# Cross attention: split keys and queries stored to DRAM and read back as pairs of heads with three terms on 96 rows, projected two sequences ahead

**Profiler page.** How to read it: one execution, slowest core, us unless ns; L and a number is a source line. 1 busy time by engine, 2 the same in 40 slices (tenths; PEclk the granted TensorE clock), 3 DMA queues, 4 the chain that set the end, 5 groups by cost and what they waited for, 6 DMA issues and landing times. The chain is left out here.

```text
span 1440.6 us, 28228 instructions
## 1 busy us (share of the span) xinstructions
PE 1236.0 (86%) x9675; PEld 975.2 (68%) x9675; DVE 1035.1 (72%) x3450; ACT 584.2 (41%) x1106; POOL 662.0 (46%) x526
## 2 busy tenths in 40 slices
PE   4877888888767999999999999999999945799993
PEld 2454555555445777787787887878878734699992
DVE  6989879877955787888888888788888742344441
ACT  2323323322213455455554555545555422344441
POOL 1444454454463453543645536455364541344442
PEclk9989888888996999999999999999999977899997
DMA  4999910000001022121122221222112248754444
GB/s 132 197 191 200 198 43 1 0 1 1 1 0 36 12 71 72 59 71 47 52 82 67 80 63 44 79 67 80 62 46 68 69 141 299 214 78 79 78 68 113
DMA packets 83106, 117.50 MB, mean 82 GB/s; under 512 B 9098, under 2 KB 70487, under 8 KB 82903
## 3 DMA queue, kind: packets, MB, share of 16 engines
q1 hardware_dynamic: 62454, 94.06, 24.4%
q0 software_dynamic: 12304, 14.10, 6.1%
q10 hardware_dynamic: 8208, 7.53, 1.9%
HBM read 81.53 MB, written 64.09 MB: 101 GB/s over the span
## 5 line engine op out<-in xcount | busy, mean ns | idle before, releaser
L1318 DVE CUSTOM_DVE_ANT_0 scored<-psum_c,bias_row 100x362 f32<-100x362 f32 x512 | 261.0, 530 | 75.4 <-issue 72.1
L1148 ACT ACTIVATE probs<-psum_c 121x800 f32<-121x800 f32 (+1 forms) x192 | 161.1, 839 | 81.7 <-PE psum_c L988 80.2
L962 PE MATMUL psum_c<-keys,qb_hi 128*100 128x362 f32 x512 | 174.7, 370 | 13.2 <-DVE row_max L1318 10.6
L289 PE MATMUL psum_m<-u_t,w_in 128*128 128x400 f32 x320 | 143.5, 580 | 36.6 <-DVE acc L528 34.9
L1982 POOL DMA_INDIRECT acc_scratch<-y,x x57 | 88.0, 1543 | 144.3 <-DMA acc_scratch<-y,x 110.5
L1236 POOL TENSOR_TENSOR rstd_c<-var_eps_c,neg_half_c 100x1 f32<-100x1 f32 x32 | 17.9, 560 | 280.6 <-DVE var_eps_c L1278 280.6
L985 PE MATMUL psum_c<-shift,shift_w 116*121 116x400 f32 (+1 forms) x384 | 140.6, 366 | 0.7 <-DVE shift L1327 0.7
L987 PE MATMUL psum_c<-qb_hi,keys 128*121 128x400 f32 (+1 forms) x384 | 133.4, 347 | 0.0
L988 PE MATMUL psum_c<-qb_lo,keys 128*121 128x400 f32 (+1 forms) x384 | 132.4, 345 | 0.0
L1229 POOL TENSOR_TENSOR qb_hi<-q_hi,block 128x800 fp32r<-128x800 f32 x64 | 97.6, 1548 | 65.9 <-DVE q_lo L1305 65.9
L962 PEld LDWEIGHTS psum_c<-keys,qb_hi 128*100 128x100 f32 x512 | 82.6, 167 | 56.0 <-DVE row_max L1318 42.3
(11 more groups left out here) (224 smaller groups left out, 3125.6 us busy)
## 6 DMA issues: line engine op xcount, KB each, us to landing
slot_scratch<-in_empty SPq DMA_DIRECT2D x3, 8643.0 KB, 96.6
w_f<-split_scratch SPq DMA_DIRECT2D x8, 2048.0 KB, 17.8
ctx_raw<-in_ctx_t SPq DMA_DIRECT2D x32, 361.0 KB, 4.5
ws_raw<-in_w SPq DMA_DIRECT2D x16, 512.0 KB, 5.9
split_scratch<-ws_hi SPq DMA_DIRECT2D x16, 512.0 KB, 2.8
split_scratch<-ws_lo SPq DMA_DIRECT2D x16, 512.0 KB, 4.4
x<-slot_scratch ACTq DMA_DIRECT2D x57, 129.0 KB, 2.5
x_res<-in_x SPq DMA_DIRECT2D x8, 400.0 KB
```

Of the source, the lines that this page charges most:

```text
L289: last = pe.matmul(proj(k), w_in[:, d, cols:cols + P], u_t[:, d, :], start=d == 0, stop=d == KD - 1)
L962: pe.matmul(psum[0:L, KV + (h + 1) % 2, 0:CP], qb_hi[p][:, g, j * L:(j + 1) * L], keys[p][:, g, :], start=True, stop=True).then_inc(pe_max, 1)
L1148: act.activation(probs[pr][0:rows, c, :].rearrange("p (a b) -> p a b", a=2), psum[0:rows, SCORE + 2 * (i % 2):SCORE + 2 * (i % 2) + 2, 0:H ...
L1318: dve.tensor_tensor_reduce(out=scored[h % 2][:], in0=psum[0:L, KV + (h + 1) % 2, 0:CP], in1=bias_row[:], scale=1.0, scalar=-3e38, op0=ALU. ...
```

**Old kernel.**

| | us |
|---|---|
| median of 3 runs | 1441.01 (1438.25 to 1441.96) |
| the profiled execution, own time | 1442.37 |
| span of its trace | 1440.6 |
| PE, DVE, ACT, POOL busy, whole span | 1236.0, 1035.1, 584.2, 662.0 |
| in 840 to 940 us, within the attention: PE, DVE, ACT, POOL busy | 93.92, 82.57, 52.24, 53.70 |
| in the same 100 us: share of the DMA engines, granted clock | 0.19, 0.98 |

**Task.**

```python
def _L0_xattn_ref(queries, keys, values, mask, Wq, Wk, Wv, Wo):
    q = jnp.einsum('bsd,hdk->bhsk', queries, Wq)      # 32 x 16 x 100 x 16
    k = jnp.einsum('bsd,hdk->bhsk', keys, Wk)         # 32 x 16 x 361 x 16
    v = jnp.einsum('bsd,hdk->bhsk', values, Wv)
    attn = jnp.einsum('bhsk,bhtk->bhst', q, k) / jnp.sqrt(jnp.asarray(DK, q.dtype))
    attn = jnp.where(mask == 0, -jnp.inf, attn)
    p = jax.nn.softmax(attn, axis=-1)
    o = jnp.einsum('bhst,bhtk->bhsk', p, v)
    o = o.transpose(0, 2, 1, 3).reshape(queries.shape[0], queries.shape[1], -1)
    return jnp.einsum('bsd,ed->bse', o, Wo)

x = x + _L0_attn_ref(_layernorm(x), ...)                 # Mamba-2
x = x + _L0_xattn_ref(_layernorm(x), ctx_1024, ctx_1024, mask, Wq, Wk, Wv, Wo)
x = x + _L0_ffn_ref(_layernorm(x), Wg, W1, W2)           # experts
```

**Modification.** The projected keys and queries are split on all 128 lanes at once, into `k_hi`, `k_lo`, `q_hi` and `q_lo`. SyncE stores the four pieces to DRAM and loads them back into `keys` and `queries`, laid out by pairs of heads: 32 rows (two heads of 16 features) for each of three terms, high by high, low by high, high by low, on 96 rows; the two heads of a pair stand in columns of their own and the rest of `queries` stays zero. A score tile takes two products of 256 columns, each a pair of heads with all three terms, and one shift product of 400 columns, now the last; it lies in the bank as two runs of 200 columns. The maxima use the first 32 rows. GpSimd's spreading is gone, and so are the small memsets that carried VectorE's waits in `maxima`. Projection of keys and queries, their split, the normalization and the context split run one sequence further ahead.

```diff
+PAIRS, PL = NH // 2, 2 * DK
+TERMS = 3
+QW = 256
...
-        q_hi = sb("q_hi", [P, KD, 2, L], F32R)
-        q_lo = sb("q_lo", [P, KD, 2, L])
-        qb_hi = pair("qb_hi", [P, NG, HG * L], F32R)
-        qb_lo = pair("qb_lo", [P, NG, HG * L], F32R)
-        keys = pair("keys", [P, NG, CP], F32R)
+        q_hi = sb("q_hi", [P, KD, L], F32R)
+        q_lo = sb("q_lo", [P, KD, L], F32R)
+        k_hi = sb("k_hi", [P, KD, CP], F32R)
+        k_lo = sb("k_lo", [P, KD, CP], F32R)
+        keys = pair("keys", [TERMS * PL, PAIRS, CP], F32R)
+        queries = pair("queries", [TERMS * PL, PAIRS, QW], F32R)
...
-        HALVES = (slice(0, 64), slice(64, P))
+        TURNS = TERMS + 2 * TERMS
+        KEY_TERM = (0, 1, 0)
+        QUERY_TERM = (0, 0, 1)
...
-        max_t = psum[0:NH, SCORE, HG * L:HG * L + L]
+        def q_psum():
+            return psum[:, MISC, 0:KD * L].rearrange("p (k l) -> p k l", k=KD)
+
+
+        max_t = psum[0:NH, O, NG * L:NG * L + L]
+
+        def score_pairs(banks):
+
+            return banks.rearrange("p (j q) -> p j q", q=QW)[:, :, 0:2 * L]
 
...
-            sp.wait_ge(act_chi, 1)
-            sp.wait_ge(p_clo, 1)
-            load(1, 0)
+            def store_turn(m, p):
+                n = at(m, p)
+                if has(m, p, -2):
+                    sp.wait_ge(kq_in[p], 16 * TURNS * m)
+                sp.wait_ge(v_klo, KD * (n + 1))
+                for term, src in enumerate((k_hi, k_lo)):
+                    sp.dma_start(key_turn[p, term].rearrange("(k q) c -> q k c", q=P), src[:].bitcast(F32)
+                                 ).then_inc(k_out, 16)
+                sp.wait_ge(v_q, n + 1)
+                for term, src in enumerate((q_hi, q_lo)):
+                    sp.dma_start(query_turn[p, term].rearrange("(k q) l -> q k l", q=P), src[:].bitcast(F32)
+                                 ).then_inc(q_out, 16)
+
+            def load_turn(m, p):
+                n = at(m, p)
+                if has(m, p, -2):
+                    sp.wait_ge(pe_score, STEPS * (n - 1))
+                sp.wait_ge(k_out, 32 * (n + 1))
+                for i in range(TERMS):
+                    sp.dma_start(keys[p][PL * i:PL * (i + 1)].bitcast(F32),
+                                 key_turn[p, KEY_TERM[i]].rearrange("(r i) c -> i r c", i=PL)).then_inc(kq_in[p], 16)
+                sp.wait_ge(q_out, 32 * (n + 1))
+                for i in range(TERMS):
+                    for j in range(2):
+                        rows = slice(PL * i + DK * j, PL * i + DK * (j + 1))
+                        sp.dma_start(queries[p][rows, :, j * L:(j + 1) * L].bitcast(F32),
+                                     query_turn[p, QUERY_TERM[i]].rearrange("(r j d) l -> j d r l", j=2, d=DK)[j]
+                                     ).then_inc(kq_in[p], 16)
+
+            for n in range(2):
+                sp.wait_ge(act_chi, n + 1)
+                sp.wait_ge(p_clo, n + 1)
+                load(1, n)
+                store_turn(0, n)
+                if n == 0:
+                    sp.wait_ge(p_zero, 2)
+                load_turn(0, n)
             weights.load(sp, 0)
 
             def sequence(m, p):
-                if has(m, p, 3):
-                    m1, p1 = after(m, p, 1)
-                    sp.wait_ge(act_chi, at(m1, p1) + 1)
-                    sp.wait_ge(p_clo, at(m1, p1) + 1)
-                    load(*after(m, p, 3))
+                if has(m, p, 4):
+                    m2, p2 = after(m, p, 2)
+                    sp.wait_ge(act_chi, at(m2, p2) + 1)
+                    sp.wait_ge(p_clo, at(m2, p2) + 1)
+                    load(*after(m, p, 4))
+                if has(m, p, 2):
+                    store_turn(*after(m, p, 2))
+                    load_turn(*after(m, p, 2))
...
             def max_scores(m, p, heads):
                 n = at(m, p)
                 for h in heads:
-                    if h % 8 == 0:
-                        pe.wait_ge(p_qb, 4 * n + 1 + h // 8)
                     if h == 0:
-                        pe.wait_ge(v_klo, KD * (n + 1))
-                    if h < 2:
+                        pe.wait_ge(kq_in[p], 16 * TURNS * (m + 1))
+                    if h < 2 and n == 0:
+                        pe.wait_ge(v_klo, 2 * KD)
+                    elif h < 2:
                         pe.wait_ge(act_v, NC * n + 2 + h)
                     else:
                         pe.wait_ge(v_max, NH * n + h - 1)
-                    g, j = h // HG, h % HG
-                    pe.matmul(psum[0:L, KV + (h + 1) % 2, 0:CP], qb_hi[p][:, g, j * L:(j + 1) * L],
-                              keys[p][:, g, :], start=True, stop=True).then_inc(pe_max, 1)
+                    r, j = h // 2, h % 2
+                    pe.matmul(psum[0:L, KV + (h + 1) % 2, 0:CP], queries[p][0:PL, r, j * L:(j + 1) * L],
+                              keys[p][0:PL, r, :], start=True, stop=True).then_inc(pe_max, 1)
 
...
             def scores(m, p, i, halves=(0, 1)):
                 n = at(m, p)
                 pr, c = i // NC, i % NC
                 start, rows = ROWS[c]
-                if i == 0:
-                    pe.wait_ge(v_shift, n + 1)
-                    pe.wait_ge(p_qb, 4 * n + 4)
                 if 0 in halves and not (type(m) is int and n == 0 and i < 2):
                     pe.wait_ge(act_exp, STEPS * n + i - 1)
                 for half in halves:
                     g = 2 * pr + half
-                    out = psum[0:rows, SCORE + 2 * (i % 2) + half, 0:HG * L]
+                    out = psum[0:rows, SCORE + 2 * (i % 2) + half, :]
                     cols = slice(start, start + rows)
-                    pe.matmul(out, shift_w[:, g, cols], shift[p][:], start=True, stop=False)
-
-                    pe.matmul(out, keys[p][:, g, cols], qb_hi[p][:, g, :], start=False, stop=False)
-                    last = pe.matmul(out, keys[p][:, g, cols], qb_lo[p][:, g, :], start=False, stop=True)
+                    for j in range(2):
+                        pe.matmul(out[:, QW * j:QW * (j + 1)], keys[p][:, 2 * g + j, cols],
+                                  queries[p][:, 2 * g + j, :], start=j == 0, stop=False)
+                    if i == 0 and half == 0:
+                        pe.wait_ge(v_shift, n + 1)
+                    last = pe.matmul(score_pairs(out), shift_w[:, g, cols],
+                                     shift[p][:].rearrange("k (j l) -> k j l", j=2), start=False, stop=True)
...
                 project_q(0, 0)
                 for c in range(NC):
                     project_v(0, 0, c)
+                project_k(0, 1)
+                norm_transposes(0, 1)
+                project_q(0, 1)
                 max_scores(0, 0, range(NH))
                 max_transpose(0, 0)
 
             def sequence(m, p):
                 nxt = after(m, p, 1) if has(m, p, 1) else None
                 prv = after(m, p, -1) if has(m, p, -1) else None
-                if nxt:
-                    project_k(*nxt)
-                    norm_transposes(*nxt)
+                aft = after(m, p, 2) if has(m, p, 2) else None
+                if aft:
+                    project_k(*aft)
+                    norm_transposes(*aft)
...
                 if prv:
-                    o_transposes(*prv, bool(nxt))
+                    o_transposes(*prv, bool(aft))
...
             def key_copy(m, p):
                 for k in range(KD):
-                    act.wait_ge(pe_k, KD * at(m, p) + k + 1)
-                    for half in HALVES:
-                        last = act.copy(keys[p][half, 2 * k + (half.start > 0), :], psum[half, KV + k, 0:CP])
-                    last.then_inc(act_khi, 1)
+                    n = at(m, p)
+                    act.wait_ge(pe_k, KD * n + k + 1)
+                    if has(m, p, -1):
+                        act.wait_ge(k_out, 32 * n)
+                    act.copy(k_hi[:, k, :], psum[:, KV + k, 0:CP]).then_inc(act_khi, 1)
 
             def queries_high(m, p):
 
                 n = at(m, p)
                 act.wait_ge(pe_q, n + 1)
                 if has(m, p, -1):
-                    act.wait_ge(p_qb, 4 * n)
-                for half in HALVES:
-                    for dst in HALVES:
-                        last = act.mul(q_hi[dst, :, int(half.start > 0), :], q_psum(half), 0.25)
-                last.then_inc(act_qhi, 1)
+                    act.wait_ge(q_out, 32 * n)
+                act.mul(q_hi[:], q_psum(), 0.25).then_inc(act_qhi, 1)
 
...
-            def block_queries(m, p):
-                n = at(m, p)
-                pool.wait_ge(v_q, n + 1)
-                if has(m, p, -2):
-                    pool.wait_ge(pe_score, STEPS * (n - 1))
-                for src, dst in ((q_hi, qb_hi), (q_lo, qb_lo)):
-                    for k in range(KD):
-                        rows = src[:, k, :, :]
-                        if src is q_hi:
-                            rows = rows.bitcast(F32)
```

(156 more changed lines are left out.)

**Forecast.** TensorE, busy 94% of the time in the attention's loop, was taken to bound the kernel. 1441 - 51 (score tiles) - 20 (query wait) + 10 (first DRAM round trip) = 1380 us, range 1350 to 1425 us.

**Outcome.** The edit cost 5.3% of the run time.

The kernel after takes 1513.95 us (median of 4 runs, 1510.31 to 1524.08), before 1440.51 (median of 4): 1.0529 times as long, 95% interval 1.0501 to 1.0556. It is slower by 73 us where 61 us less were forecast.

What follows compares the result with a forecast made beforehand.

Steps and rivals of the forecast that it cites:

- shorter score tiles: Attention loop: two of a tile's three products go from 400 to 256 columns, saving 1.6 us a sequence, 51 us in all.
- The wait for the low piece of the queries: TensorE's longest remaining wait, 6.4 us in eight sequences: most expected gone, about 0.6 us a sequence, 20 us in all.
- The prediction's step of 21.2 us: Time a sequence takes in the attention's loop, read from 128 maxima products, eight sequences, in 170 us.
- The way through DRAM: Storing and reloading key and query pieces: nothing in the loop, some 10 us for the first round trip ahead of it.
- ten query pieces a sequence: Added DRAM traffic: ten smaller query pieces a sequence, besides two stores and three loads of key pieces.
- The strongest way to the other side: Loop: pieces land one after another, keys alone 22.5 us; TensorE waits some 4 us a sequence, about 1510 us; slower: chance 0.11.

**Why the prediction was wrong.**

The main cause: the change narrowed the 16 products a sequence that find the row maxima from 128 rows to 32. Those products stand among products on 96 to 128 rows, and beside them TensorE no longer loads weights under the running product: the next product starts 0.33 us after one of them instead of 0.17. With these products on 96 rows instead, nothing else altered and the same traffic through DRAM, the changed kernel took 1348.5 us instead of 1514.0 and was 6.3% faster than the kernel before, so narrowing them cost 165 us. In the kernel before, which doesn't send keys and queries through DRAM, narrowing the same products to 32 rows cost 85 us by itself (1524.8 us against 1439.8).

1. The failed step is an omission. The sum, 1441 us less 51 for shorter score tiles, less 20 for a wait, plus 10 for the first way through DRAM, had no term for the maxima products: their narrowing was put at nothing without a reason, and products were priced by their columns alone. With 32 rows the products of a round wait for each other's weights: a round of one maxima product and one score tile takes 0.95 us instead of the 0.59 that 96 rows need. Of the 16 in a step, the eight ahead of score tiles and transposes cost 0.27 to 0.37 us each; those beside the value products cost under 0.1 us (one step with 64 rows, its first maxima product at 802.41 us, against one with 96, at 816.47 us). With 64 rows the round was as long, 0.94 us, at the full clock throughout, and the kernel took 1435 us in its one execution: 87 us are the lost overlap, near the 85 that it cost the kernel before. A rule of the Trainium skill in "TensorEngine Tiling (Array Packing)", section Tiling Modes, fits this: changing the tiling mode drains the engine, with 64 and 32 rows as modes of their own beside 128. The page gives no price and doesn't say that a product on few rows changes the mode by itself. The traces agree in the times alone (0.33 us on 32 and 64 rows, 0.17 on 96 and 128); no run here shows the mode.

2. The second part of the loss is the clock, which the sum gave no term either. Amid the maxima products on 32 rows the granted clock fell to 1.2 GHz fourteen times from 500 to 1160 us, some 190 us in all, and rose again in the dense projections after them; a step at the full clock took 21.8 us, the mean step 24.2, which over 31 steps is 76 us. It agrees with the 79 us between the kernel with 32 rows and the one with 64. TensorE was busy 100% in the profile meanwhile, so its busy share didn't warn. What exactly brings the clock down wasn't settled: it fell with 32 rows and the narrower score tiles, not with 64 rows at the same starts, and not with 32 rows in the kernel before, where the overlap was lost too (1525 us, clock 1.00).

3. The shorter score tiles came as forecast: 0.42 us a tile where the kernel before takes 0.57 (840.10 to 840.67 us), or 12 x 0.15 = 1.8 us a sequence, 1.6 forecast.

4. The wait for the low piece of the queries was to go, for 0.6 us a sequence. It went, and so did the products' waits for the row maxima. The kernel before, 600 to 1100 us (total, times, longest):

```profile
PE psum_c L1018 <- DVE q_lo L1305: 18.4, 22, 1.5
PE psum_c L962 <- DVE row_max L1318: 5.2, 17, 0.3
```

   That is about 1.05 us a step, of which the kernel after shows none on its products; its weight loads still wait for maxima. With the maxima on 96 rows the step fell by 22.25 - 19.03 = 3.2 us in all, where 2.2 were forecast, and the time by 91 us instead of 61. Tiles and waits make some 2.9 of the 3.2 by this count, which no run of its own shows; the rest wasn't traced. The prediction's step of 21.2 us was read too short, from a window that eight sequences don't fill: it was 22.25 us. No term of the sum hung on it.

5. The way through DRAM was to cost 10 us ahead of the loop and nothing in it. The first transpose of maxima came 7.7 us later, and the maxima products waited for a DMA once, at the first load, for 7.2 us of their 8.6 idle in the page of the kernel after:

```profile
L1017 PE MATMUL psum_c<-keys,queries 32*100 32x362 f32 x512 | 209.2, 440 | 8.6 <-DMA queries<-query_turn 7.2
```

   In the loop the loads always landed in time, also when the step shrank to 19.0 us and the DMA engines were busy 0.77 of the time. The prediction counted ten query pieces a sequence; the change moves eight, two stores and six loads.

6. The strongest way to the other side that the prediction named was about 1510 us, nearly the measured time, but by another mechanism: late loads at which TensorE would wait 4 us in each sequence. In the loop it didn't wait for them at all. The number was right by accident.

Laid end to end, the runs give -91 us for the change with its maxima on 96 rows (1439.8 to 1348.5), +87 for the lost overlap and +79 for the clock, together 74 against 73 measured. As differences of successive runs they add up by themselves; what bears them out is the steps' lengths, which give 31 x 2.73 = 85 us and 31 x 2.46 = 76 us for the last two.

**What to carry to other kernels.**

Before narrowing a product's contraction to 64 or 32 rows, look at its neighbours on TensorE: set between score tiles on 96 to 128 rows, each such product cost here about 0.35 us. Filling the rows up, here with terms that lay there anyway, cost nothing: 362 columns took 0.17 us from start to start on 96 rows as on 128. Read TensorE by the distance from start to start and by the idle time of its weight loads; its busy share was 100% both in the kernel of 1514 us and in the one of 1435 us. Price every product that a diff reshapes, also those whose columns stay the same.

**What the runs showed of the hardware that was not expected.**

- Products of 362 columns on 32 and on 64 rows among products on 96 to 128 rows both hold TensorE for 0.33 us until the next start, on 96 rows or 128 for 0.17. The weight load that follows one on 32 rows begins 0.33 us after its start; after one on 128 rows it began 0.01 us after it.
- The Trainium skill says in "TensorE: Matmul & The Clock Gate", section Why this matters for your kernels, that a single product with K=32 takes the same time as one with K=128. No run here times one alone; set between wider products it took 0.33 us to the next start against 0.17.
- The clock fell to 1.2 GHz with TensorE busy 100% of the time (0.86 in the mean from 500 to 1160 us). With the same starts and 64 rows instead of 32 it stayed at 2.4 GHz (1.00 from 480 to 1160 us).
